# First block table from six batches' counts, first two blocks' loads in the last pair, padding behind block 9's rows

## The chip, the core and the metric

The kernel runs on one core of a Trainium2 chip. The metric is the device time of one execution in microseconds. Engines: PE (TensorE), ACT (ScalarE), DVE (VectorE), POOL (GpSimd) and SP (SyncE, which only issues transfers). Each runs its own instruction list in order; they meet at semaphores.

## What is computed

A tokenizer makes 256 image tokens for each of 8 sequences; 128 text tokens are appended, so h is 8 x 384 x 192. Then:

```
h = h + attention(layernorm(h))              # 12 heads of 64, over the 384 tokens of each sequence
x = layernorm(h)                             # 3072 tokens x 192
top2, idx = top_k(x @ Wr.T, 2)               # 8 experts
w = softmax(top2)
y_e = gelu(x @ Wi[e].T + bi[e]) @ Wo[e].T + bo[e]      # hidden width 768
out = h + sum over the two chosen e of w_e * y_e
```

## The kernel before

**Attention** runs over batches b = 0 to 7 (one sequence each) and in a batch over six steps p (two heads each, "pairs"). In step p PE makes the scores of pair p+1, projects q and k of pair p+2, multiplies pair p-1's probabilities with v (`head_pair`), and transposes pair p's probabilities. Step 0 also adds the previous batch's output rows into h and makes v. Batches 1 to 6 are a hardware loop, batch 7 stands behind it (`more=False`) and has no further scores in its last step. PE writes its products into a ring of four PSUM banks (`BankRing`): `ring.fill` waits until the bank's last reader is through, `ring.copied` until all products up to a mark have been read. ACT and DVE walk the same ring with `seen`, so a product that PE makes at another place must be passed at the same place by both.

**Routing.** In batch b the tokens of batch r = b - 1 are routed beside the attention: layernorm, logits, the two best experts (`route_choose`, step 4), masks (`route_masks`), a product that gives each row its rank within its expert (`route_rank`), weights (`route_weights`), slots (`route_slots`). POOL then scatters each of the 2 x 3 tiles of rows into `xg` ("routed_rows"), which has a region of slots for each expert (`scatter_rows`, semaphore `s_scat`). `pre[:, :, 0]` holds per partition how many rows each expert has had so far; summed over partitions by a product with `ones` it gives the counts `nxt`.

**Expert blocks.** 31 blocks (`NBLK`) of 256 rows, each of one expert. Two tables tell each block's expert (`bex`) and first row (`brow`): the first, for blocks 0 to 9 (`FIRST` = 10), is of full blocks alone and is made on DVE by `head_counts`, `head_experts`, `head_rows` from the counts of the batches routed so far; `r_blk` tells that it is ready. The second, for the rest, is made during blocks 4 and 5. Batch 7's rows are routed beside the blocks: `last_transposes` (n = 0), `last_logits` (n = 1), `last_rank` and `last_slots` (n = 3), `scatter_rows(7)` on POOL behind the weights of block 7. Each expert's region is then padded to a full block by `pad_region`, eight transfers on SP's queue; `r_end` tells that the ends are known.

In step n PE makes the hidden products of block n+1 (`hidden`, L871), transposes the rows of block n+2 (`block_transpose`, L859) and multiplies block n's hidden values with the down weights (`expert_rows`, L884 and L885). ACT makes Gelu and the high parts, DVE the low parts, the results and the address copy (L1579). Rows come by SP (`load_rows` into `xr`, two buffers, semaphore `b_load`), up weights by POOL (`load_weights` into `wu`, two buffers, `bw_load`). `weights_next(n)` loads block n+3 once block n+1's hidden products are made; `scatter_next(n)` adds block n's results into `out`.

**Order around the change.** SP: load of the down weights; wait `r_blk`, wait for the rows of batches 0 to 6, rows of blocks 0 and 1; wait `h_done`, store of h; `load_next(n)` for n = 0 to 7 (loads block n+2), with the padding behind n = 5; then a wait for the second table, all rows and all padding; the other loads. POOL in the last step of batch 7: `scatter_rows(6)`, then up weights of blocks 0 and 1, `route_rstd(7)`, `rows_scattered(6)` (which frees the row buffers for batch 7), `weights_next(-1)`. PE in that step: `head_pair` of pair 4, `route_rank(6)` with the totals, the transposes, then `head_pair` of pair 5 behind `ring.copied(B, step_made)`, output rows, first block. In SBUF, `wu`, `xr` and the other buffers of the expert stage lie over those of the attention.

## Time and profile before

| | before |
|---|---|
| median of 3 runs | 897.28 us (896.19 to 898.39) |
| the profiled execution | 899.36 us |
| its span, first to last instruction | 897.7 us |
| busy: PE, DVE, ACT, POOL | 792.4, 609.6, 515.9, 357.6 us |
| DMA moved | 110.58 MB |

A timeline row has the start in microseconds from the span's start, the time from the first to the last instruction of the row, engine, line of the kernel, operation, output tile <- input tiles, the count, and in brackets the idle time of the engine before it and what ended it. Instructions of one kind that follow each other are merged into one row. "SPq" and "DVEq" are an engine's issuing side. A landing is the time from the issue of a transfer to its last byte's semaphore. The two stretches concerned are 560 to 660 us (last batch, first blocks) and 675 to 725 us (blocks 5 to 10).

### The profile page before, as it was taken

The numbers are of one execution on the slowest core, as the hardware profiler recorded it, in microseconds if no ns is written. First come the engines' busy times: TensorE is split into PE (matmuls) and PEld (weight loads), VectorE is DVE, ScalarE is ACT, GpSimd is POOL, SyncE is SP. The second block draws the span as 40 slices with busy tenths as digits, with TensorE's granted clock in tenths as the row PEclk, the third lists the DMA queues.
The fourth block names the chain that finished last, engine by engine and source line by source line (L and its number), as shares of the span: only waits on it lengthen the run. The fifth ranks groups of instructions, "written<-read, shape, count | busy, mean of one in ns | idle before, by whom it ended". The sixth has DMA issues, their size and how long they took to land.

```text
span 897.7 us, 18953 instructions
## 1 busy us (share of the span) xinstructions
PE 792.4 (88%) x5456; PEld 652.9 (73%) x5457; DVE 609.6 (68%) x1619; ACT 515.9 (57%) x1373; POOL 357.6 (40%) x399
## 2 busy tenths in 40 slices
PE   2647999999999999999999999996898799999994
PEld 1436667777777777766766776764897699999993
DVE  0367786787787787787787788775467366666663
ACT  1424776676576576477477567571656255555551
POOL 6751322325324424423423423424146345455544
PEclk9988999999999999999999999999799799999997
DMA  5526000401400400400401500664778788888883
GB/s 150 127 70 219 9 1 1 167 2 36 167 0 35 166 0 35 166 0 35 166 0 35 166 0 30 258 269 147 258 186 249 210 210 215 221 219 219 219 206 53
DMA packets 47012, 110.58 MB, mean 123 GB/s; under 512 B 6593, under 2 KB 34082, under 8 KB 39458
## 3 DMA queue, kind: packets, MB, share of 16 engines
q0 software_dynamic: 17248, 51.38, 21.4%
q1 hardware_dynamic: 29730, 58.79, 20.7%
q8 instruction: 17, 0.28, 0.1%
q14 instruction: 17, 0.14, 0.0%
HBM read 74.27 MB, written 36.05 MB: 123 GB/s over the span
## 4 chain that ended last, share of the span: by engine, by line
PE 58%; DVE 14%; issue 9%; ACT 7%; POOL 5%; DMA 4%; SPq 1%; DVEq 0%; POOLq 0%; ACTq 0%
PE bank L871 11%; PE bank L702 7%; PE sbank L682 7%; PE sbank L884 7%; PE bank L670 6%; PE bank L710 5%; ACT pr L990 5%; PE bank L661 5%; PE bank L693 4%; POOL g L453 4%; DVE pr L1430 3%; PE sbank L885 3%; DVE nmax L1416 3%; DMA xr<-routed_rows 2%; DVE kT L1249 2%
## 5 line engine op out<-in xcount | busy, mean ns | idle before, releaser
L503 POOL TENSOR_SCALAR pr<-pr,rinv 128x384 f32<-128x384 f32 x96 | 125.1, 1313 | 303.5 <-DVE rinv L1420 290.8
L990 ACT ACTIVATE pr<-sbank,nmax 128x384 f32<-128x384 f32 x288 | 165.1, 585 | 69.0 <-DVE nmax L1416 68.8
L532 POOL DMA_INDIRECT out<-yv,dst x62 | 99.1, 1598 | 119.6 <-DVE yv L1600 90.6
L1416 DVE TENSOR_REDUCE nmax<-sbank 128x2 f32<-128x768 f32 x144 | 133.3, 953 | 17.4 <-PE sbank L682 12.4
L693 PE MATMUL bank<-ident,pr 128*128 128x128 f32 x864 | 112.7, 276 | 18.7 <-DVE kT L1249 17.8
L1103 ACT ACTIVATE hg<-bank,bi_t 128x256 f32<-128x256 f32 x186 | 77.6, 475 | 87.4 <-PE bank L871 87.3
L693 PEld LDWEIGHTS bank<-ident,pr 128*128 128x128 f32 x864 | 96.2, 140 | 31.9 <-DVE kT L1249 28.6
L871 PE MATMUL bank<-xT,wu 128*128 128x256 f32 x930 | 116.5, 284 | 1.5 <-DMA wu<-up_parts 0.8
L871 PEld LDWEIGHTS bank<-xT,wu 128*128 128x128 f32 x930 | 111.0, 191 | 5.8 <-issue 3.6
L670 PE MATMUL bank<-xb,wq 128*128 128x384 f32 x480 | 111.3, 363 | 1.8 <-DVE xb L1233 1.5
L884 PE MATMUL sbank<-wd,hT 128*128 x372 | 111.5, 368 | 1.0 <-DVE yv L1597 0.8
L1584 DVE TENSOR_TENSOR hT<-hg,hT 128x512 fp32r<-128x512 f32 x93 | 61.5, 690 | 72.5 <-ACT hT L1108 72.5
L976 ACT ACTIVATE pT<-bank 128x384 f32<-128x384 f32 x240 | 103.3, 510 | 3.9 <-PE bank L693 3.6
L682 PE MATMUL sbank<-kT,qT 64*128 64x384 f32 x864 | 101.8, 358 | 3.9 <-ACT pr L990 2.4
L702 PE MATMUL bank<-pT,v 128*64 128x384 f32 x576 | 103.5, 494 | 1.6 <-ACT pT L976 1.6
L670 PEld LDWEIGHTS bank<-xb,wq 128*128 128x128 f32 x480 | 81.6, 193 | 25.4 <-issue 23.5
L682 PEld LDWEIGHTS sbank<-kT,qT 64*128 64x128 f32 x864 | 70.9, 184 | 39.5 <-ACT pr L990 28.1
L885 PE MATMUL sbank<-wd,hT 128*128 x372 | 93.7, 252 | 0.0
L1430 DVE TENSOR_SCALAR pr<-pr,rinv 128x384 f32<-128x384 f32 x192 | 74.3, 429 | 1.7
L702 PEld LDWEIGHTS bank<-pT,v 128*64 128x64 f32 x576 | 37.4, 136 | 47.6 <-issue 44.4
L884 PEld LDWEIGHTS sbank<-wd,hT 128*128 128x128 f32 x372 | 70.7, 190 | 1.6 <-issue 1.6
L885 PEld LDWEIGHTS sbank<-wd,hT 128*128 128x128 f32 x372 | 71.9, 193 | 0.0
(208 smaller groups left out, 1123.5 us busy)
## 6 DMA issues: line engine op xcount, KB each, us to landing
wu<-up_parts POOLq DMA_DIRECT2D x32, 1152.0 KB, 6.8
up_parts<-up SPq DMA_DIRECT2D x8, 1152.0 KB, 4.2
down_parts<-down SPq DMA_DIRECT2D x8, 1152.0 KB, 6.6
xr<-routed_rows SPq DMA_DIRECT2D x32, 258.0 KB, 3.1
wd<-down_parts SPq DMA_DIRECT2D x1, 5760.0 KB, 17.5
down<-in_WoT SPq DMA_DIRECT2D x8, 576.0 KB, 5.9
wd<-down_parts SPq DMA_DIRECT2D x1, 3456.0 KB, 11.3
up<-in_WiT SPq DMA_DIRECT2D x8, 384.0 KB, 3.5
```

What stands on the lines that cost most here:

```text
L503: pool.tensor_scalar(pr[p % 2][:, hd, 0, :], pr[p % 2][:, hd, 0, :], rinv[:, p % 2, 0, hd:hd + 1], None, ALU.mult).then_inc(p_norm, 1)
L670: last = pe.matmul(bank[g][:, 0:SEQ], wq[:, w_, c0:c0 + P], xb[x_][:, kt, :], start=i == 0, stop=i == len(STACKED) - 1)
L682: last = pe.matmul(sbank[:, half + hd, 0:SEQ], qT[p % 2][a][r_, m * P:(m + 1) * P], kT[p % 2][c][r_, :], start=i == 0, stop=i == len(PARTS ...
L693: last = pe.transpose(bank[g][:, m * P:(m + 1) * P], pr[p % 2][:, hd, m, j * P:(j + 1) * P], ident[:])
L702: last = pe.matmul(bank[g][hd * DH:(hd + 1) * DH, 0:SEQ], v[:, j, n * DH:(n + 1) * DH], pT[:, hd, j, :], start=j == 0, stop=j == MT - 1)
L871: last = pe.matmul(HB[q][:, c * BR:(c + 1) * BR], wu[u][:, w_, f * P:(f + 1) * P], xT[u][x_][:, kt, :], start=k == 0, stop=k == len(STACKE ...
L884: pe.matmul(YB[j][:, 0:2 * D], hT[u][0][:, f, j * P:(j + 1) * P], parts, start=f == 0, stop=False)
L885: last = pe.matmul(YB[j][:, 0:D], hT[u][1][:, f, j * P:(j + 1) * P], high, start=False, stop=f == FT - 1)
L976: act.activation(pT[:, hd, j, :], bank[g][:, 0:SEQ], ACT.Copy).then_inc(g_free[g], 1)
L990: act.activation(pr[p % 2][:, hd, m, :], sbank[:, half + hd, 0:SEQ], ACT.Exp, bias=nmax[:, p % 2, m, hd:hd + 1], accum_out=rsum[:, p % 2, ...
L1416: dve.tensor_reduce(nmax[:, p % 2, m, :], sbank[:, half:half + 2, 0:SEQ], AX_X, ALU.max, negate=True).then_inc(s_max, 1)
L1430: dve.tensor_scalar(pr[p % 2][:, hd, m, :], pr[p % 2][:, hd, m, :], rinv[:, p % 2, m, hd:hd + 1], None, ALU.mult).then_inc(v_norm, 1)
```

## The change

- The counts for the first table are made by a product of their own (`rows_counted`) at the end of step 0 of batch 7, from six batches; `head_counts` follows there, `head_experts` at the end of step 2, `head_rows` at the end of step 4, and `r_blk` is raised in step 5 behind the copy of pair 4's result. The assertion on `FIRST` counts six batches.
- `route_rank`, `route_masks`, `route_weights` and `route_slots` of batch 6 stand in batch 7 where they stand in the other batches: masks behind the first copy of step 5, the rank product behind its transposes, weights and slots at its end. Before, masks and weights were in step 4 and rank and slots ahead of step 5's transposes.
- SP waits for the rows of six batches before it loads blocks 0 and 1. POOL loads their up weights in step 5, ahead of `scatter_rows(6)`.
- `xr` no longer lies over attention buffers.
- The eight padding transfers stand behind `load_next(7)`, the load of block 9's rows.

```diff
--- before.py
+++ after.py
@@ -39,7 +39,7 @@
 NBLK_LOADED = NBLK + 1
 FIRST = 10
 
-assert FIRST <= (2 * (NTOK - SEQ) - E * (BR - 1)) // BR
+assert FIRST <= (2 * (NTOK - 2 * SEQ) - E * (BR - 1)) // BR
 SLOTS = E * REGION + BR
 XW = 2 * P
 ROW = XW + 2
@@ -232,9 +232,9 @@
 
 
 
+        xr = [sb(ro, f"xr{u}", [P, 2, ROW]) for u in range(2)]
         mo = ExitStack()
         wu = [sb(mo, f"wu{u}", [P, 3, F], F32R) for u in range(2)]
-        xr = [sb(mo, f"xr{u}", [P, 2, ROW]) for u in range(2)]
         dst = [sb(mo, f"dst{u}", [P, 2, 2]) for u in range(2)]
         dst_next = [sb(mo, f"dst_next{u}", [P, 2, 2]) for u in range(2)]
         xT = [[sb(mo, f"xT{u}{s}", [P, 2, BR], F32R) for s in range(2)] for u in range(2)]
@@ -406,18 +406,17 @@
                 load_rows(n + 2, u)
 
             sp.wait_ge(r_blk, 1)
-            sp.wait_ge(s_scat, 16 * 2 * MT * (B - 1))
+            sp.wait_ge(s_scat, 16 * 2 * MT * (B - 2))
             for u in range(2):
                 load_rows(u, u)
             sp.wait_ge(h_done, B * MT)
             sp.dma_start(out[0:NTOK, :].rearrange("(t p) d -> p t d", p=P), h[:]).then_inc(h_out, 16)
             for n in range(FIRST - 2):
                 load_next(n, n % 2)
-                if n == 5:
-                    sp.wait_ge(s_rpad, 16)
-                    sp.wait_ge(r_end, 1)
-                    for e in range(E):
-                        pad_region(e)
+            sp.wait_ge(s_rpad, 16)
+            sp.wait_ge(r_end, 1)
+            for e in range(E):
+                pad_region(e)
 
             sp.wait_ge(r_blk, 2)
             sp.wait_ge(s_xginit, 16)
@@ -503,10 +502,20 @@
                     pool.tensor_scalar(pr[p % 2][:, hd, 0, :], pr[p % 2][:, hd, 0, :], rinv[:, p % 2, 0, hd:hd + 1], None,
                                        ALU.mult).then_inc(p_norm, 1)
 
+            def load_weights(n, u):
+                expert = pool.value_load(bex[0:1, bass.ds(n, 1)], min_val=0, max_val=E - 1)
+                pool.dma_start(wu[u][:].rearrange("p s f -> p (s f)"),
+                               up_parts[bass.ds(expert, 1), :, :].rearrange("o p c -> p (o c)")).then_inc(bw_load[u], 16)
+
             def batch(b, route, more):
                 for p in range(NPAIR):
                     if more or p + 1 < NPAIR:
                         normalise(b, p + 1)
+                    else:
+                        pool.wait_ge(s_parts, 32 * E)
+                        pool.wait_ge(r_blk, 1)
+                        for u in range(2):
+                            load_weights(u, u)
                     if route and p == 1:
                         route_rstd(b - 1)
                     if route and p == NPAIR - 1:
@@ -520,11 +529,6 @@
                 batch(b, route=True, more=True)
             batch(B - 1, route=True, more=False)
 
-            def load_weights(n, u):
-                expert = pool.value_load(bex[0:1, bass.ds(n, 1)], min_val=0, max_val=E - 1)
-                pool.dma_start(wu[u][:].rearrange("p s f -> p (s f)"),
-                               up_parts[bass.ds(expert, 1), :, :].rearrange("o p c -> p (o c)")).then_inc(bw_load[u], 16)
-
             def scatter_results(n, u):
                 for j in range(2):
                     pool.wait_ge(b_yw, 2 * n + j + 1)
@@ -542,10 +546,6 @@
                 pool.sem_inc(y_free[1 - u], 1)
                 scatter_results(n, u)
 
-            pool.wait_ge(s_parts, 32 * E)
-            pool.wait_ge(r_blk, 1)
-            for u in range(2):
-                load_weights(u, u)
             route_rstd(B - 1)
             rows_scattered(B - 2)
             weights_next(-1)
@@ -726,17 +726,17 @@
                                          start=kt == 0, stop=kt == 1)
                 last.then_inc(g_full[g], 1)
 
-            def route_rank(b, r, total=False):
+            def route_rank(b, r):
 
                 pe.wait_ge(r_masks, r + 1)
                 g = ring.fill(b)
                 pe.matmul(bank[g][:, 0:E * MT], tri[:], msum[:], start=True, stop=False)
-                last = pe.matmul(bank[g][:, 0:E * MT], ones[:], pre[:].rearrange("p e t -> p (e t)"), start=False, stop=True)
-                if total:
-                    pe.matmul(bank[g][:, E * MT:E * MT + E], ones[:], pre[:, :, MT - 1], start=True, stop=False)
-                    last = pe.matmul(bank[g][:, E * MT:E * MT + E], ones[:],
-                                     msum[:].rearrange("p (e t) -> p e t", e=E)[:, :, MT - 1], start=False, stop=True)
-                last.then_inc(g_full[g], 1)
+                pe.matmul(bank[g][:, 0:E * MT], ones[:], pre[:].rearrange("p e t -> p (e t)"), start=False, stop=True).then_inc(g_full[g], 1)
+
+            def rows_counted(b):
+                pe.wait_ge(r_slot, B - 2)
+                g = ring.fill(b)
+                pe.matmul(bank[g][:, 0:E], ones[:], pre[:, :, 0], start=True, stop=True).then_inc(g_full[g], 1)
 
 
             transpose_tokens(0, 0)
@@ -777,8 +777,6 @@
                     else:
                         head_pair(b, p - 1 if p else NPAIR - 1)
                     pair_made = ring.mark()
-                    if route and not more and p == 5:
-                        route_rank(b, b - 1, total=True)
                     if scored:
                         scores(b, p + 1, 2)
                     if projected:
@@ -795,6 +793,8 @@
                             for m in range(MT):
                                 for j in range(2):
                                     values(b, m, j)
+                        if not more:
+                            rows_counted(b)
                     elif p == 2 and route:
                         for kt in range(2):
                             route_transpose(b, b - 1, kt)
@@ -805,7 +805,7 @@
                             ring.copied(b, step_made)
                             route_logits(b)
                     elif p == 5:
-                        if route and more:
+                        if route:
                             route_rank(b, b - 1)
                         ring.skip(3)
                     step_made = ring.mark()
@@ -1030,8 +1030,6 @@
                         seen.skip()
                     else:
                         seen.passed()
-                    if route and not more and p == 5:
-                        seen.passed()
                     if made:
                         projected(b, p, 1)
                     probs_copied(b, 0, 0)
@@ -1049,6 +1047,8 @@
                             for m in range(MT):
                                 for j in range(2):
                                     values(b, m, j)
+                        if not more:
+                            seen.passed()
                     elif p == 2 and route:
                         copy_rows(b - 1)
                         for kt in range(2):
@@ -1058,11 +1058,8 @@
                             tokens(b)
                         if route:
                             logits_copied(b)
-                    elif p == 4:
-                        if route and not more:
-                            gap_exp(b - 1)
                     elif p == 5:
-                        if route and more:
+                        if route:
                             gap_exp(b - 1)
                             seen.passed()
                         seen.skip(3)
@@ -1309,9 +1306,7 @@
                 step(dve.tensor_tensor(pre[:, :, 1], pre[:, :, 0], msum3[:, :, 0], ALU.add), r)
                 dve.tensor_tensor(pre[:, :, 2], pre[:, :, 1], msum3[:, :, 1], ALU.add).then_inc(r_masks, 1)
 
-            def slots_from(product, r, total):
-                if total:
-                    dve.tensor_copy(nxt[:], product[:, E * MT:E * MT + E])
+            def slots_from(product):
                 for c in range(2):
                     last = dve.tensor_tensor(tmp[:, c, :], product[:, 0:E * MT], m01[:, c].rearrange("p e t -> p (e t)"), ALU.mult)
                 return last
@@ -1322,16 +1317,17 @@
                 step(dve.tensor_reduce(slotf[:], tmp[:].rearrange("p c (e t) -> p c t e", e=E), AX_X, ALU.add), r)
                 dve.tensor_copy(sloti[:], slotf[:]).then_inc(r_slot, 1)
 
-            def route_slots(b, r, total=False):
+            def route_slots(b, r):
 
                 g = seen.ready(b)
-                slots_from(bank[g], r, total).then_inc(g_free[g], 1)
+                slots_from(bank[g]).then_inc(g_free[g], 1)
                 seen.emptied(b, g)
                 slots_written(r)
 
             def last_slots(r):
                 dve.wait_ge(l_full, 3)
-                table_step(slots_from(sbank[:, 3, :], r, True))
+                dve.tensor_copy(nxt[:], sbank[:, 3, E * MT:E * MT + E])
+                table_step(slots_from(sbank[:, 3, :]))
                 slots_written(r)
 
             tables = [0]
@@ -1365,7 +1361,6 @@
                 table_step(dve.tensor_scalar(row_no[:], bn[:, :, 0], float(BR), None, ALU.mult))
                 table_step(dve.tensor_tensor(bexf[:, head], bexf[:, head], row_no[:, head], ALU.add))
                 table_step(dve.tensor_copy(brow[:, head], bexf[:, head]))
-                dve.engine_nop().then_inc(r_blk, 1)
 
             def blocks_done():
                 table_step(dve.tensor_scalar(done[:], finc[:], -1.0, float(FIRST), ALU.mult, ALU.add))
@@ -1493,8 +1488,8 @@
                         seen.skip()
                     else:
                         pair_copied(b, p - 1 if p else NPAIR - 1)
-                    if route and not more and p == 5:
-                        route_slots(b, r, total=True)
+                    if not more and p == 5:
+                        dve.engine_nop().then_inc(r_blk, 1)
                     if scored:
                         inverted(b, p + 1, 1)
                         row_max(b, p + 1, 2)
@@ -1509,7 +1504,7 @@
                         route_rows(r)
                     elif route and p == 4:
                         route_choose(b, r)
-                    elif route and more and p == 5:
+                    elif route and p == 5:
                         route_masks(r)
                     if scored:
                         inverted(b, p + 1, 2)
@@ -1523,7 +1518,14 @@
                             for m in range(MT):
                                 for j in range(2):
                                     values(b, m, j)
+                        if not more:
+                            g = seen.ready(b)
+                            table_step(dve.tensor_copy(nxt[:], bank[g][:, 0:E]))
+                            dve.engine_nop().then_inc(g_free[g], 1)
+                            head_counts()
                     elif p == 2:
+                        if not more:
+                            head_experts()
                         if route:
                             seen.passed()
                             seen.passed()
@@ -1536,16 +1538,12 @@
                             seen.passed()
                             seen.logits_mark = seen.mark()
                     elif p == 4:
-                        if route and not more:
-                            route_masks(r)
-                            route_weights(r)
+                        if not more:
+                            head_rows()
                     elif p == 5:
-                        if route and more:
+                        if route:
                             route_weights(r)
                             route_slots(b, r)
-                        if not more:
-                            head_counts()
-                            head_experts()
                         seen.skip(3)
 
             batch(0, route=False, more=True, first=True)
@@ -1558,7 +1556,6 @@
             highs.leave_loop()
             batch(B - 1, route=True, more=False, first=False)
             pair_copied(B, NPAIR - 1)
-            head_rows()
             blocks_done()
             for m in range(MT):
                 output_added(B, B - 1, m)
```

## Rows read from the trace of the kernel before

**Rows 1.** The page, busy tenths of 40 slices.

```profile
PE   2647999999999999999999999996898799999994
```

**Rows 2.** Timeline of PE, 564 to 708 us.

```profile
578.06 1.20 PE L693 MATMUL bank<-ident,pr 128*128 128x128 f32 x9 [0.34 <-DVE kT L1249]
...
613.41 2.16 PE L702 MATMUL bank<-pT,v 128*64 128x384 f32 x12 [0.67 <-ACT pT L976]
...
630.66 1.08 PE L859 MATMUL bank<-ident,xr 128*128 128x128 f32 x4 [8.23 <-DMA xr<-routed_rows]
...
634.15 8.82 PE L871 MATMUL bank<-xT,wu 128*128 128x256 f32 x60
...
647.21 3.78 PE L871 MATMUL bank<-xT,wu 128*128 128x256 f32 x30
...
689.11 3.68 PE L871 MATMUL bank<-xT,wu 128*128 128x256 f32 x30 [0.82 <-DMA wu<-up_parts]
701.86 1.12 PE L859 MATMUL bank<-ident,xr 128*128 128x128 f32 x4 [9.07 <-DMA xr<-routed_rows]
```

**Rows 3.** Timeline of DVE, last two pairs and block 4.

```profile
607.39 0.16 DVE L1300 TENSOR_TENSOR wts<-mx 128x3 f32<-128x3 f32 x1
...
608.47 0.17 DVE L1310 TENSOR_TENSOR pre<-pre,msum 128x8 f32<-128x8 f32 x1
...
609.39 0.56 DVE L1425 COPY oT<-bank 128x384 f32<-128x384 f32 x1
...
612.06 0.16 DVE L1350 TENSOR_SCALAR base<-eo 128x8 f32<-128x8 f32 x1
...
613.12 0.23 DVE L1357 TENSOR_TENSOR bcmp<-finc,bn 1x80 f32<-1x80 f32 x1
...
617.02 0.29 DVE L1371 TENSOR_SCALAR done<-finc 128x8 f32<-128x8 f32 x1
...
622.46 0.35 DVE L1441 TENSOR_TENSOR h<-h,bank 128x192 f32<-128x192 f32 x1 [1.60 <-PE bank L710]
...
685.14 0.25 DVE L1579 COPY dst_next<-xr 128x4 int32<-128x4 int32 x1
```

**Rows 4.** Timeline of PE, hidden products of blocks 8 and 10.

```profile
708.05 3.62 PE L871 MATMUL bank<-xT,wu 128*128 128x256 f32 x30
...
723.03 3.68 PE L871 MATMUL bank<-xT,wu 128*128 128x256 f32 x30
```

**Rows 5.** Timeline of SP, from 622 us (rows, store of h, pads).

```profile
623.00 1.59 SPq L401 DMA_DIRECT2D xr<-routed_rows  x2
...
678.48 9.45 SPq L397 DMA_DIRECT2D routed_rows<-pads  x8
689.12 67.55 SPq L401 DMA_DIRECT2D xr<-routed_rows  x9
...
694.49 16.22 SPq L401 DMA_DIRECT2D xr<-routed_rows  x2
```

**Rows 6.** Landings, by line (L525 wu, L401 xr, L397 pads); store of h.

```profile
DMA to landing us min/median/max: 5.5/6.8/10.7
...
DMA to landing us min/median/max: 2.7/3.1/12.7
...
DMA to landing us min/median/max: 3.6/9.5/10.4
...
out<-h SPq DMA_DIRECT2D x1, 2304.0 KB, 12.8
```

**Rows 7.** Timeline of POOL, up weights of block 8.

```profile
691.47 1.21 POOL L525 DMA_DIRECT2D wu<-up_parts  x1
```

**Rows 8.** Timeline of ACT, its first Gelu.

```profile
636.74 1.28 ACT L1103 ACT_TABLE_LOAD   x1 [1.62 <-PE bank L871]
```

**Rows 9.** Windows: length, PE busy, granted clock, DMA share, GB/s.

```profile
634.00:643.00 9.00, 9.00 (x65) 0.78 0.59 179
716.00:724.00 8.00, 8.00 (x65) 1.00 0.79 209
```

## The prediction

> **What bounds the kernel now.** I read the page first, then the timeline of each engine where attention hands over to the experts, then the landings of the transfers that PE waits for. PE is busy nine tenths or more of nearly every slice [rows 1]; the two dents behind the attention are the subject. In the first, PE stops after its last output rows and waits 8.23 us for the rows of block 0, whose load SP issued at 623.00 [rows 2, 5]: SP stood behind the scatter of batch 6, and the table was ready only when the last pair was over, before 617.02 [rows 3]. In the second, PE waits 9.07 us for the rows of block 8, up to 701.86 [rows 2]: their load was issued at 689.12, behind eight padding transfers [rows 5], and the slowest landing of such a load is 12.7 us where the median is 3.1 [rows 6]. Both dents are on PE's path. Behind them a block costs (723.03 - 708.05) / 2 = 7.49 us [rows 4], PE bound, so what is won before block 10 stays won.
>
> Names: T0 is the first transpose of block 0, H(n) the start of the hidden products of block n; before, T0 = 630.66, H(0) = 634.15, H(2) = 647.21, H(7) = 689.11 and H(10) = 723.03 [rows 2, 4].
>
> **Part A, the start. Removed:** the wait for table and scatter. The table now comes from batches 0 to 5, whose rows landed a batch earlier, and r_blk is raised behind the copy of pair 4's result, 609.39 + 0.56 = 609.95 [rows 3], before 617.02. SP issues the two row loads at about 611 and 612, POOL the two weight loads beside them. The loads of wu take 5.5 to 10.7 us, those of xr 2.7 to 12.7 [rows 6]; even at the upper ends they have landed by 613 + 12.7 = 626, at the medians by 620. The last add into h ends at 622.46 + 0.35 = 622.81 [rows 3], so T0 could be 622.95, 7.7 us earlier. POOL's six scatters of batch 6 now queue behind its two weight issues and a later slot list; nothing of the first ten blocks reads these rows. They must be gone before routed rows of batch 7 are written, after block 0's hidden products: cover of over 10 us.
>
> **Added in the last pair.** The rank product of batch 6 moves from ahead of the transposes to behind them, and the last pair's product waits until its bank is empty. The chain on DVE: 609.95, pT copy 0.55 to 610.5, masks 1.25 (in the trace from 607.39 to 608.47 + 0.17) to 611.75; rank 0.6; ACT's exponential behind its last copy, which ended just ahead of 613.41 and moves up with the transposes by the rank's 0.9, so about 612.5; the weights' steps and the two slot products, some 1.1, to 613.7. The product started at 613.41 behind an ACT copy [rows 2], now at 613.85: 0.4 us lost (bounds 0 and 1.5; all of masks and weights, from 607.39 up to the copy at 609.39, is 2.0 [rows 3]). The four steps of head_rows in pair 4 replace masks and weights there, while DVE waits for PE: nothing; without that cover 0.9.
>
> **Added in the first step.** One small PE product (0.25) and, on DVE, the copy and five table steps. The same five took 613.12 - 612.06 = 1.06 [rows 3], with the copy 1.25. Queued behind them are the row maxima of pair 1, and in that pair PE already waits 0.34 for DVE's kT (578.06, [rows 2]): no slack. I take 0.8 lost (bounds 0 and 1.3). head_experts in pair 2 falls into an idle stretch of DVE: nothing, or 0.2. So T0 = 622.95 + 0.4 + 0.8 = 624.15, 6.5 us earlier.
>
> **Clock.** Before, the granted clock was at its lower level, 1.2 GHz, when PE took up work again: mean 0.78 in 634 to 643 [rows 9]. T0 to H(0) took 3.49, the 60 products of blocks 0 and 1 8.82, against 3.62 for 30 at full clock [rows 2, 4]. At 2.4 GHz that is some 2.7 and 7.2, 2.4 us less. But ACT's table load of 1.28 [rows 8] and its Gelu chain of two blocks (about 3.7 each) then end last, and hold the high part of block 2's rows: 2.7 to H(0), 1.2 to its first third, 1.3 table, 7.4 for both chains, 1.4 for the high and low parts of block 2 and 0.7 of handing over make H(2) = T0 + 14.7 where it was 16.55, gain 1.85 (bounds 0 and 2.4).
>
> **Queue.** Next on SP is the store of h, 2304 KB, which took 12.8 us among other loads [rows 6]. Alone, issued at about 624.7, it lands near 634; the rows of block 2, issued at 628.3 on the same queue, come behind it, some 634.8, and are wanted at T0 + 9.65 = 633.8. Lost 0.9 (bounds 0 and 3). A = 6.5 + 1.85 - 0.9 = **7.5 us** (5 to 9). From H(2) to H(7) the order of work is as before.
>
> **Part B, the padding**, in the times of the trace of before. Block 8's load goes out about 0.7 us behind the address copy that ends at 685.39 [rows 3], at 686 instead of 689.12, and no longer behind pads; wanted at 691.8, there in time. The 0.82 wait of H(7) for weights [rows 2] goes: H(7) = 688.3. What is late next is POOL: it issues block 8's weights at 691.47 [rows 7], behind the six scatters of batch 7 and two result scatters, which the change leaves. Median landing 6.8 [rows 6]: H(8) = 698.5, H(9) = 706 if its weights (issued about 698.3) take 6.8, 709 if they take 10.7 beside the pads; I take 707.2, so transposes of block 10 are wanted at 710.8.
>
> The pads now follow block 9's load, issued at 694.49 [rows 5]. Their issues spanned 678.48 to 687.93, 9.45 for eight, 1.18 each [rows 5]; so first 695.7, last 704.8. Block 10's load waits for all of them: the new wait. A pad lands 3.6 to 10.4 after its issue, median 9.5 [rows 6]; 9.5 was measured beside the scatter of batch 7, which is over now, so I take 6: 710.8. Value load 1.1, landing 3.1: rows at 715.0, a stall of 4.2 us. From transposes to H(10) it is 7.49 - 3.62 = 3.9 at full clock and was 708.05 - 701.86 = 6.2 after a long stall [rows 2, 4]; I take 5.5. H(10) = 720.5, B = **2.5 us** (bounds: 3.6 and full clock give 716.5, so 6.5; 10.4 and 6.2 give 725.6, so -2.6). The stall of 9.07 is mostly moved two blocks on, not removed.
>
> Sum 10.0. The profiled execution took 899.36 (span 897.7, 1.7 outside), so 889.4; the median, 897.28, lies 2.1 lower: **887.3**.
>
> **Rivals.** (1) The pads are cheap once the scatter is away: they land 3.6 after issue. B = 6.5, sum 14.0, 883.3. For it: the first pad did land in 3.6; against: weights and results of the blocks share the engines. The Trainium skill, DMA: Bandwidth & Descriptors, Anatomy of one DMA, fits a transfer as 2.0 us plus its bytes over 436 GB/s; an estimate from it is 2.6 us for a pad, and the sum would be about 15. Its median landing in this trace, 9.5, speaks against that.
> (2) PE's clock is low over the first blocks all the same, since transposes with gaps precede them. The 1.85 goes: 889.2. For: it fell in the first dent; against: that dent was 8.23 us with nothing in it. The Trainium skill, TensorE: Matmul & The Clock Gate, Part 1, ties the clock to how busy PE has been recently; it leaves both open.
> (3) The pads land at their slowest (10.4): B = -2.6, sum 4.9, 892.4.
> (4) The start gains little: rank, counts, clock and store all cost their upper bounds, so A = 7.5 - 1.1 - 0.5 - 1.85 - 2.1 = 1.95, and B is 0: 895.3.
> (5) Slower: the pads are served only in what the blocks' transfers leave. In 716 to 724 these took 0.79 of the engines at 209 GB/s [rows 9]; the 0.21 left is 55 GB/s, and the eight pads (8 x 258 KB, 2.1 MB) would need 38 us, up to 734. Block 10's load waits for the last one: with A as forecast nothing is gained if that lands at 720 (15 us after its issue), and it is slower by over 0.3% beyond 723. At 724 H(10) is 724 + 4.2 + 6.2 = 734.4, the sum 7.5 - 11.4 = -3.9, 901.2. Against: once PE stalls, at 710.8, the blocks ask for nothing more, and the pads get the engines.
> That the change does not do what it says, that is, the first table holds fewer than ten full blocks is excluded by the assertion: (4608 - 2040) / 256 = 10.03.
>
> **How the numbers follow.** Forecast as summed 0.53, (1) 0.16, (2) 0.13, (3) 0.11, (4) 0.04, (5) 0.03. About 0.3%, 2.7 us, is what can be told from no change. The forecast and (1) to (3) are faster by more, 0.93, of which I give 0.01 to their edges: faster 0.92, within 0.3% 0.05, slower 0.03. Range: from just below (1) to (3), 883.0 to 892.5, leaves out under 2 in 10 with the tails of each case.
>
> **What would show it.** First issue of xr near 611, landed before the last output rows end; T0 about 1.5 us behind them; the last pair's product released by DVE's slot products, and pair 1 late by under a microsecond; full clock over blocks 0 and 1; no wait at block 8's transposes, one of about 4 us at block 10's, released by xr, with the pads' landing before it; H(8) released by wu. It is wrong if block 10 finds its rows there, if a wait for weights takes the place of either stall, or if the last batch's pairs grow by more than 1.3 us.

## The result, and the profile after

The changed kernel takes 892.41 us (median of 6 runs, 891.19 to 894.26), the kernel before, run beside it, 897.59 (6 runs, 896.19 to 898.96): ratio 0.9945, interval 0.9929 to 0.9961. That is 5.2 us less where 10.0 were forecast: the right side, half the size, and 0.1 us inside the upper end of the range. In two later jobs the same kernel came to 0.9918 (0.9899 to 0.9937) and 0.9922 (0.9903 to 0.9941), so some 6 us over the three.

The profiled execution took 891.19 us with a span of 889.4; the one of before took 899.36. It was the shortest of its six, and the one of before was longer than all six that ran beside it, so their difference of 8.2 us is more than the medians say. The page's row of PE: of the dents [rows 1], the first has become shallower (8 and 9 tenths for 6 and 8), the second only in its first slice (9 and 7 for 8 and 7).

```profile
PE   2657999999999999999999999998999799999994
```

The timeline of PE, beside [rows 2] and [rows 4] (columns as there):

```profile
577.68 1.20 PE L693 MATMUL bank<-ident,pr 128*128 128x128 f32 x9 [0.87 <-DVE kT L1246]
...
613.19 0.40 PE L733 MATMUL bank<-msum,tri 128*128 128x24 f32 x2 [0.50 <-DVE pre L1307]
...
614.67 2.16 PE L702 MATMUL bank<-pT,v 128*64 128x384 f32 x12 [0.86 <-DVE tmp L1311]
...
624.22 0.63 PE L859 MATMUL bank<-ident,xr 128*128 128x128 f32 x4 [0.49 <-issue]
...
627.29 8.67 PE L871 MATMUL bank<-xT,wu 128*128 128x256 f32 x60
...
640.26 3.83 PE L871 MATMUL bank<-xT,wu 128*128 128x256 f32 x30
...
681.52 3.82 PE L871 MATMUL bank<-xT,wu 128*128 128x256 f32 x30
...
693.17 5.96 PE L871 MATMUL bank<-xT,wu 128*128 128x256 f32 x30 [3.98 <-DMA wu<-up_parts]
...
708.85 0.66 PE L859 MATMUL bank<-ident,xr 128*128 128x128 f32 x4 [2.22 <-DMA xr<-routed_rows]
...
713.47 3.75 PE L871 MATMUL bank<-xT,wu 128*128 128x256 f32 x30
```

T0 is 624.22 (forecast 624.15; why that is luck stands further below), and the rows of block 0 are no longer what ends its wait: 0.49 us, "issue". H(2) is 640.26, 6.95 us earlier than before. H(7) comes without its 0.82 us wait. Then H(8) waits 3.98 us for weights, where before block 8's transposes waited 9.07 for rows, and block 10's transposes wait 2.22 for rows: the dent is still there, in two pieces, with other names. H(10) is 713.47, 9.56 earlier than 723.03; 20 blocks later the lead is 1.2 us smaller (below).

The timeline of DVE, beside [rows 3]. L1523 is the copy of the counts and L1350 the last of the five table steps behind it, L1420 the copy of pair 4, L1311 the slot products, L1436 the last add into h:

```profile
570.01 0.16 DVE L1523 COPY nxt<-bank 128x8 f32<-128x8 f32 x1
...
571.03 0.17 DVE L1350 TENSOR_TENSOR_SCAN finc<-ones,full 128x8 f32<-128x8 f32 x1
...
610.68 0.56 DVE L1420 COPY oT<-bank 128x384 f32<-128x384 f32 x1 [1.60 <-PE bank L702]
...
614.20 0.27 DVE L1311 TENSOR_TENSOR tmp<-bank,m 128x24 f32<-128x24 f32 x2
...
623.76 0.35 DVE L1436 TENSOR_TENSOR h<-h,bank 128x192 f32<-128x192 f32 x1 [1.60 <-PE bank L710]
```

The table work fits between the copy of v and the row maxima as costed: 570.01 to 571.20. Pair 1 waits 0.87 us for kT where it waited 0.34. The rank product stands at 613.19, behind the last mask step (L1307), the last pair's at 614.67, released by L1311.

The timeline of SP, beside [rows 5], and then the landings of the eight pads (L397: least, median, most) and of block 8's weights (L507):

```profile
612.29 1.59 SPq L401 DMA_DIRECT2D xr<-routed_rows  x2
...
627.90 59.95 SPq L401 DMA_DIRECT2D xr<-routed_rows  x8
688.67 9.71 SPq L397 DMA_DIRECT2D routed_rows<-pads  x8
705.65 33.87 SPq L401 DMA_DIRECT2D xr<-routed_rows  x6
```

```profile
DMA to landing us min/median/max: 4.8/6.6/7.4
...
DMA to landing us min/median/max: 8.2/8.2/8.2
```

The first rows go out at 612.29, 10.7 us earlier, with no scatter to wait for. The pads go out from 688.67, the last at 698.06, and land 4.8 to 7.4 us later; block 10's load follows them at 705.65. The weights of block 8 were issued at 684.73 and took 8.2. POOL's timeline shows why no earlier: six scatters of batch 7's rows and two of block 4's results stand ahead (last of these eight, then the weights):

```profile
683.73 1.57 POOL L536 DMA_INDIRECT out<-yv,dst  x1 [0.30 <-issue]
684.73 1.20 POOL L507 DMA_DIRECT2D wu<-up_parts  x1
```

### The profile page after: what moved, and what is told of

Read it like the earlier page. It is cut to its first block, busy times and chain, and to the rows that moved or that the text cites. A ratio compares the mean times of both kernels' runs of the same rounds, so it can differ in the third digit from the quotient of the medians.

```text
span 889.4 us, 18953 instructions
## 1 busy us (share of the span) xinstructions
PE 798.0 (90%) x5454; PEld 659.2 (74%) x5455; DVE 608.8 (68%) x1619; ACT 516.7 (58%) x1373; POOL 356.3 (40%) x399
## 4 chain that ended last, share of the span: by engine, by line
PE 62%; DVE 16%; ACT 8%; issue 8%; DMA 3%; POOL 2%; DVEq 1%; POOLq 0%; ACTq 0%; SPq 0%
PE bank L871 11%; PE bank L702 8%; PE sbank L682 7%; PE sbank L884 6%; PE bank L670 6%; PE bank L710 5%; PE bank L661 5%; ACT pr L990 4%; PE bank L693 4%; DVE pr L1425 3%; DVE nmax L1411 3%; PE sbank L885 3%; DVE kT L1246 2%; ACT pT L976 1%; PE bank L859 1%
## 5 line engine op out<-in xcount | busy, mean ns | idle before, releaser
L1411 DVE TENSOR_REDUCE nmax<-sbank 128x2 f32<-128x768 f32 x144 | 133.5, 953 | 16.8 <-PE sbank L682 11.8
L871 PE MATMUL bank<-xT,wu 128*128 128x256 f32 x930 | 121.4, 289 | 4.5 <-DMA wu<-up_parts 4.0
L871 PEld LDWEIGHTS bank<-xT,wu 128*128 128x128 f32 x930 | 115.5, 193 | 8.2 <-issue 6.3
L682 PEld LDWEIGHTS sbank<-kT,qT 64*128 64x128 f32 x864 | 71.4, 186 | 39.2 <-ACT pr L990 28.1
```

The costliest lines, as they stand in the source:

```text
L682: last = pe.matmul(sbank[:, half + hd, 0:SEQ], qT[p % 2][a][r_, m * P:(m + 1) * P], kT[p % 2][c][r_, :], start=i == 0, stop=i == len(PARTS ...
L871: last = pe.matmul(HB[q][:, c * BR:(c + 1) * BR], wu[u][:, w_, f * P:(f + 1) * P], xT[u][x_][:, kt, :], start=k == 0, stop=k == len(STACKE ...
L1411: dve.tensor_reduce(nmax[:, p % 2, m, :], sbank[:, half:half + 2, 0:SEQ], AX_X, ALU.max, negate=True).then_inc(s_max, 1)
```

## The experiments

The same work stands at another position in each trace: A, the start of batch 6's output rows in the last batch, lies anywhere from 557.7 to 560.4 us in the thirteen traces, in kernels with and without the change alike. So I compare stages. Each number below is a difference of two starts in the PE timeline of that kernel's trace. H(n) and T0 are as in the prediction.

| trace | A to T0 | T0 to H(2) | H(2) to H(7) | H(7) to H(10) | H(10) to H(30) |
|---|---|---|---|---|---|
| before, first | 71.4 | 16.5 | 41.9 | 33.9 | 150.2 |
| before, second | 71.5 | 16.6 | 42.9 | 33.0 | 150.6 |
| changed, first | 66.0 | 16.0 | 41.3 | 31.9 | 151.5 |
| changed, second | 64.5 | 15.5 | 41.2 | 34.3 | 151.5 |
| changed, third | 64.5 | 15.8 | 41.3 | 33.5 | 151.5 |
| start alone | 64.5 | 15.5 | 43.3 | 33.2 | 151.6 |
| padding alone | 71.8 | 16.5 | 41.0 | 35.0 | 150.4 |
| changed, wu on its old place | 64.5 | 15.4 | 40.9 | 34.2 | 150.4 |
| before, wu 64 bytes on | 72.1 | 17.5 | 42.8 | 33.6 | 151.6 |
| pads four and four | 64.5 | 15.4 | 42.2 | 30.0 | 151.6 |
| batch 7's rows later | 64.5 | 15.9 | 41.2 | 32.8 | 151.6 |
| four and four, wu's place | 66.0 | 16.1 | 42.6 | 28.4 | 150.1 |
| the same, scatters in threes | 64.6 | 15.7 | 42.4 | 24.1 | 150.5 |

**Both kernels again.** No edit.

> The kernel before once more, for a second trace. The two traces so far differ by 8.3 us of span, the medians by 5.2. Theory A (the profiled execution of before was a slow one in the stretch concerned): here one of the two dents is shorter than 8.23 and 9.07 us, or the clock is high at block 0, and block 10's hidden products start 2 to 4 us earlier than 723.0 counted from the same place in the attention. Theory B (the dents are the same in every execution, and the difference between traces lies in the attention or behind block 10): both dents within 0.5 us, and the spans differ elsewhere.

> The changed kernel once more. Theory A: stretches as in its first trace (T0 624.2, block 8's weights 3.98 us late, block 10's rows 2.22 us late), median 892.4. Theory B: the waits of the first trace vary between executions, since they hang on transfers that land under load: the wait at block 8 or 10 comes out 1 to 3 us longer, and the low clock falls on another stretch.

The kernel before took 897.80 us (12 runs), beside 898.11 for its other runs of that job; the changed one 891.63 (6 runs), ratio 0.9918. What the kernel before waits for rows from 600 to 720 us in its second trace (total, times, longest), then PE of the changed kernel at blocks 8 and 10 in its second:

```profile
PE bank L859 <- DMA xr<-routed_rows: 17.0, 2, 8.7
```

```profile
691.72 5.34 PE L871 MATMUL bank<-xT,wu 128*128 128x256 f32 x30 [3.20 <-DMA wu<-up_parts]
...
708.99 0.65 PE L859 MATMUL bank<-ident,xr 128*128 128x128 f32 x4 [3.79 <-DMA xr<-routed_rows]
...
715.19 3.75 PE L871 MATMUL bank<-xT,wu 128*128 128x256 f32 x30
```

Theory B holds: the dents of before are nearly the same in its second trace, 8.7 and 8.3 against 9.07 and 8.23, and no stage is 2 us shorter. Of the changed kernel the waits do vary: H(7) to H(10) took 34.3 where the first trace had 31.9. Block 10's rows were waited for 2.22 us in the first trace, 3.79 in the second and 3.96 in the third (below): the first one's was a lucky one.

**The change without its padding part.**

```diff
             for n in range(FIRST - 2):
                 load_next(n, n % 2)
-            sp.wait_ge(s_rpad, 16)
-            sp.wait_ge(r_end, 1)
-            for e in range(E):
-                pad_region(e)
+                if n == 5:
+                    sp.wait_ge(s_rpad, 16)
+                    sp.wait_ge(r_end, 1)
+                    for e in range(E):
+                        pad_region(e)
```

> The change without its padding part: the eight pads stand behind block 7's load again. If the start is worth 7 us and the padding 2.5 (forecast): 890 to 891 us, the 9 us wait at block 8 stays, none at block 10. If the padding part brought nothing and the start all of the 5.2: the time of the changed kernel, 892.4. If the padding part costs time: below 892.

892.54 us (6 runs), ratio to before 0.9925 (0.9905 to 0.9946). PE from block 7 to block 10 (L872 is `hidden`, L860 the transposes):

```profile
682.17 5.32 PE L872 MATMUL bank<-xT,wu 128*128 128x256 f32 x30 [1.97 <-DMA wu<-up_parts]
693.70 1.12 PE L860 MATMUL bank<-ident,xr 128*128 128x128 f32 x4 [6.20 <-DMA xr<-routed_rows]
...
700.30 3.75 PE L872 MATMUL bank<-xT,wu 128*128 128x256 f32 x30
...
715.38 3.86 PE L872 MATMUL bank<-xT,wu 128*128 128x256 f32 x30
```

The long wait is still at block 8's transposes, 6.20 us, with 1.97 at block 7's weights; block 10 waits for nothing. The whole kernel is within 1 us of the changed one (892.54 against 891.63): by the medians nearly all of the gain is the start's. By the stages H(2) to H(10) is 76.5 us here, in a single trace, and 74.5 on the mean of the changed kernel's three, so the padding part would be worth 2.0.

**The padding part alone**, in the kernel before.

```diff
             for n in range(FIRST - 2):
                 load_next(n, n % 2)
-                if n == 5:
-                    sp.wait_ge(s_rpad, 16)
-                    sp.wait_ge(r_end, 1)
-                    for e in range(E):
-                        pad_region(e)
+            sp.wait_ge(s_rpad, 16)
+            sp.wait_ge(r_end, 1)
+            for e in range(E):
+                pad_region(e)
```

> The kernel before with the pads alone moved behind block 9's load. Forecast: 2.5 us faster than before, 895.1, with a wait for block 8's weights in place of that for its rows and a short one at block 10. If the wait has only moved: 897.6. If the parts add up, this gain and that of the start alone make 5.2 together.

899.97 us (12 runs), ratio 1.0011 (0.9992 to 1.0030): no gain, and a loss of 1 us on the middle value that the interval does not tell from nothing. PE from block 7 (L870 and L858):

```profile
688.60 3.68 PE L870 MATMUL bank<-xT,wu 128*128 128x256 f32 x30
...
700.41 6.51 PE L870 MATMUL bank<-xT,wu 128*128 128x256 f32 x30 [4.18 <-DMA wu<-up_parts]
...
715.93 0.66 PE L858 MATMUL bank<-ident,xr 128*128 128x128 f32 x4 [1.67 <-DMA xr<-routed_rows]
...
723.55 1.68 PE L870 MATMUL bank<-xT,wu 128*128 128x256 f32 x13
```

The 9 us have become 4.18 at block 8's weights, products at 6.51 us instead of 3.7, as the granted clock over them is 0.53, and 1.67 at block 10's rows with a second fall (0.50 from 716.7 to 723.5), so that it takes 7.6 us from there to H(10) where 5.5 were forecast. H(2) to H(10) is 76.0 us, before 75.8 and 75.9. The time of the long wait has only moved.

**Where wu lies.** Blocks 10 to 30 take 151.5 us in each trace of the changed kernel and 150.2 and 150.6 before. The same products do it: from one start to the next on `wu`, over these blocks, it is 122 ns on the mean in place of 119 (the median is 119 in place of 114 to 117; the expectations below say 119 and 116). The granted clock is 1.00 there in both kernels. The change moves `xr` ahead of `wu`, 2 x 2064 bytes (4160 as they are placed, 4 x 1024 and 64). Two edits undo it and do it alone:

```diff
@@ changed kernel
         xr = [sb(ro, f"xr{u}", [P, 2, ROW]) for u in range(2)]
+        gap = sb(ro, "gap", [P, 240])
         mo = ExitStack()
         wu = [sb(mo, f"wu{u}", [P, 3, F], F32R) for u in range(2)]
+        gap2 = sb(mo, "gap2", [P, 16])
@@ kernel before
+        gap = sb(ro, "gap", [P, 16])
         mo = ExitStack()
         wu = [sb(mo, f"wu{u}", [P, 3, F], F32R) for u in range(2)]
+        gap2 = sb(mo, "gap2", [P, 240])
```

> The changed kernel with 960 bytes of nothing ahead of wu and 64 behind it, so that wu starts at the same place modulo 1024 bytes as in the kernel before; order of work untouched. In the changed kernel the products on wu start 119 ns apart instead of 116, and blocks 10 to 30 take 151.5 us instead of 150.4. Place theory (xr's new home moved wu off its place): back to 116 ns and 150.4, in all 1 to 2 us faster than the changed kernel, 890 to 891. Rival (it comes from the order of the blocks in the six-batch table, or from the transfers beside them): 119 ns and 151.5 stay, and so does the time.

> The kernel before with wu alone moved up by 64 bytes, all behind it by 1024. Place theory: the products on wu go from 116 to 119 ns, blocks 10 to 30 from 150.4 to 151.5 us. Rival (table or transfers): both stay.

The hidden products of blocks 10 and 30, of the changed kernel with wu back on its place, then of the kernel before with wu moved; block 30 of the changed kernel last, whose block 10 is the 713.47 above:

```profile
714.48 3.62 PE L873 MATMUL bank<-xT,wu 128*128 128x256 f32 x30
...
864.83 3.68 PE L873 MATMUL bank<-xT,wu 128*128 128x256 f32 x30
```

```profile
723.73 1.44 PE L873 MATMUL bank<-xT,wu 128*128 128x256 f32 x10
...
875.30 3.82 PE L873 MATMUL bank<-xT,wu 128*128 128x256 f32 x30
```

```profile
864.93 3.82 PE L871 MATMUL bank<-xT,wu 128*128 128x256 f32 x30
```

864.83 - 714.48 = 150.35 and 875.30 - 723.73 = 151.57; in the changed kernel 864.93 - 713.47 = 151.46. The place theory is shown both ways: 1.2 us in 20 blocks hang on 64 bytes of address, no matter which table or order. The last column of the table parts the thirteen traces in the same way: 150.1 to 150.6 in the six with `wu` on its old place, 151.5 to 151.6 in the seven without. The time of the whole kernel can't show it: 890.27 (6 runs), ratio 0.9909 (0.9887 to 0.9931), against 0.9945, 0.9918 and 0.9922. The kernel before with wu moved was run once, 901.34 us.

**Four pads behind block 7's load, four behind block 8's.**

```diff
             for n in range(FIRST - 2):
                 load_next(n, n % 2)
-            sp.wait_ge(s_rpad, 16)
-            sp.wait_ge(r_end, 1)
-            for e in range(E):
-                pad_region(e)
+                if n == 5:
+                    sp.wait_ge(s_rpad, 16)
+                    sp.wait_ge(r_end, 1)
+                    for e in range(E // 2):
+                        pad_region(e)
+                elif n == 6:
+                    for e in range(E // 2, E):
+                        pad_region(e)
```

> The changed kernel with four pads behind block 7's load and four behind block 8's, the gap of 8.4 us between two loads of SP holding four issues of 1.2 each. Theory (block 10's rows wait only because the last pad lands 17 us behind block 9's load): the wait for xr at block 10 (2.2 and 3.8 us) goes; the wait for block 8's weights stays or grows by up to 2 us, as in the run with the start alone, where pads and these weights shared the engines. Together 0 to 3 us faster than the changed kernel. Rival (the moved work only changes which wait is last, weights being late by POOL's queue): the same time.

887.82 us (6 runs), ratio 0.9882 (0.9859 to 0.9905). PE at blocks 8 to 10 (L875, L863):

```profile
692.81 6.23 PE L875 MATMUL bank<-xT,wu 128*128 128x256 f32 x30 [4.01 <-DMA wu<-up_parts]
...
706.37 0.60 PE L863 MATMUL bank<-ident,xr 128*128 128x128 f32 x4
...
710.23 3.82 PE L875 MATMUL bank<-xT,wu 128*128 128x256 f32 x30
```

No wait at block 10's transposes (706.37), 4.01 for block 8's weights. H(7) to H(10) falls from 34.3, 33.5 and 31.9 to 30.0; from A to H(10) it is 152.1 us, in the changed kernel 155.1 to 155.6, so the rival's "same time" is out. The theory holds: it was the last pad's landing, 17 us behind block 9's load, that block 10 waited for.

**Batch 7's row scatters behind block 8's weights.**

```diff
             weights_next(4)
-            scatter_rows(B - 1)
             scatter_next(4, 1, 0)
-            for n in range(5, FIRST - 3):
-                weights_next(n)
-                scatter_next(n, (n - 1) // 2, n % 2)
+            weights_next(5)
+            scatter_rows(B - 1)
+            scatter_next(5, 2, 1)
+            weights_next(6)
+            scatter_next(6, 2, 0)
```

> The changed kernel with POOL's six scatters of batch 7 behind block 4's result scatters and block 8's weights. Theory (block 8's weights are late because POOL is busy with the scatters from 674 to 684): they go out 4 us earlier, at about 680.5, the wait of 3.2 to 4 us before block 8's products goes, and block 10 then waits longer for xr, since the pads end no earlier: 2.2 to 3.8 become 5 to 7. Net 0 to 1 us. If instead the wait moves nowhere: 3 to 4 us faster.

892.35 us (6 runs), ratio 0.9934 (0.9911 to 0.9957): nothing gained that the time shows. PE (L872, L860):

```profile
687.19 3.81 PE L872 MATMUL bank<-xT,wu 128*128 128x256 f32 x30
...
700.32 5.87 PE L872 MATMUL bank<-xT,wu 128*128 128x256 f32 x30 [5.47 <-DMA wu<-up_parts]
707.65 0.66 PE L860 MATMUL bank<-ident,xr 128*128 128x128 f32 x4 [1.46 <-DMA xr<-routed_rows]
```

Block 8 starts at 687.19 without a wait; block 9's weights, now behind the scatters and beside the pads, are 5.47 us late. I had expected the wait at block 10's rows; that one shrank to 1.46. POOL's queue is as full as before, and what is late is the next block's weights.

**The split and wu's place together; and then the scatters in two threes.**

> The changed kernel a third time, to have it timed beside the next two. The stages of its traces add up to 7 to 8 us less than before, less 1.2 for the slower products on wu, so 6 to 6.5: about 891.5 where before is 897.8. If the waits of the first trace (4.0 at block 8, 2.2 at block 10) are the rule: 890. If those of the second (3.2, 3.8): 891 to 892.

> The four and four pads together with wu back on its place modulo 1024. If place and pads are two separate losses: 1.2 us below the split alone, 9 us less than the changed kernel's start gain leaves, that is 886.5. Products on wu 116 ns apart, blocks 10 to 30 150.4 us, no wait for xr at block 10, 4 us for block 8's weights. If the place matters only where transfers are heavy, the gain is gone with the pads' stall: 887.8.

> As split_wu1024, and POOL's six scatters of batch 7 in two threes, with block 4's results and block 8's weights between them. Theory (what is late at block 8 is the issue of its weights, behind 10 us of POOL's queue; with the pads gone early nothing takes that wait's place): weights go out at about 680, the 4 us wait at block 8 goes, at most 1.5 us for block 9's weights; 2.5 to 4 us faster than split_wu1024, 883. Rival (as in the run with the rows last, the wait moves to block 9's weights): same as split_wu1024.

The third has, beside the edits of the split and of wu's place:

```diff
-            def scatter_rows(r):
+            def scatter_rows(r, copies=range(2)):
...
-                for c in range(2):
+                for c in copies:
...
             weights_next(4)
-            scatter_rows(B - 1)
+            scatter_rows(B - 1, range(0, 1))
             scatter_next(4, 1, 0)
-            for n in range(5, FIRST - 3):
-                weights_next(n)
-                scatter_next(n, (n - 1) // 2, n % 2)
+            weights_next(5)
+            scatter_rows(B - 1, range(1, 2))
+            scatter_next(5, 2, 1)
+            weights_next(6)
+            scatter_next(6, 2, 0)
```

Beside a before of 899.36: changed 891.96 (6 runs), 0.9922; split and place 888.11 (4 runs), 0.9891 (0.9868 to 0.9914); with the threes **884.02** (5 runs), 0.9838 (0.9819 to 0.9856). What the changed kernel waits for in its third trace:

```profile
PE bank L859 <- DMA xr<-routed_rows: 4.0, 1, 4.0
...
PE bank L871 <- DMA wu<-up_parts: 3.3, 1, 3.3
```

PE in the last one, hidden products of blocks 7 to 10:

```profile
680.68 3.79 PE L879 MATMUL bank<-xT,wu 128*128 128x256 f32 x30 [1.44 <-DMA wu<-up_parts]
...
689.26 3.69 PE L879 MATMUL bank<-xT,wu 128*128 128x256 f32 x30 [0.18 <-issue]
...
697.23 3.59 PE L879 MATMUL bank<-xT,wu 128*128 128x256 f32 x30
...
704.80 3.69 PE L879 MATMUL bank<-xT,wu 128*128 128x256 f32 x30
```

Of the second stall 1.44 us at block 7's weights are left, and 8.6, 8.0 and 7.6 us for the three blocks instead of 7.5. Place and split do not show as a sum in the time (888.11 where 886.5 was expected, with 887.82 for the split in the job before), only in the trace, where blocks 10 to 30 take 150.1. The last kernel is 1.6% faster than before and 0.9% faster than the changed one; it came out 1.0 us above its expectation of 883.

## Why the prediction was half right

**The start: right in size.** Forecast 7.5 us up to H(2). Over the three traces A to T0 is 65.0 against 71.45 (6.45; forecast 6.5), T0 to H(2) 15.8 against 16.55 (0.8; forecast 0.95 as clock gain less store). Of the steps up to T0, the first rows go out at 612.29, the counts cost 0.53 us more wait in pair 1 (0.8 said), and the last pair's product is released by the slot products, as said. The last pair's loss did not come: the transposes ahead of that product now start sooner, so that it follows pair 4's by 6.25 us (608.42 to 614.67, traced) where before it was 6.21 (0.4 said). Rival 4 is out. That T0 of the first trace is within 0.1 us of the forecast is luck: this execution came to A 1.0 us earlier than the one of before (558.20, 559.24) and then lost 1.5 us to the clock, as told below.

**T0 to H(2): right by two errors.** In the second trace, with the clock full there, this stretch is 15.5 us, and 14.7 + 0.9 = 15.6 was forecast. But the 60 products of blocks 0 and 1 took 7.86 us where 7.2 were said, and ACT's chain, which was to end last, did not: block 2's rows were ready for the products at 638.94, T0 + 14.8, and PE came to them 0.7 us later from its own products with the down weights and the transposes of batch 7's rows. So the clock was worth 1.1 us and not 1.85. The rows of block 2 landed at 634.41, before those 60 products ended at 634.71, so the store of h cost nothing where 0.9 was said.

**The clock, rival 2, in parts.** The first trace has the lower level, 1.2 GHz, for a while at block 0, the second has not; the third has it too (0.83 in the mean of 624 to 634). Windows of the first (length, PE busy, granted clock, DMA share, GB/s), then of the second:

```profile
597.00:600.00 3.00, 2.81 (x24) 0.83 0.92 319
600.00:604.00 4.00, 4.00 (x22) 0.70 1.01 431
626.00:630.00 4.00, 3.45 (x18) 0.57 1.05 338
```

```profile
598.00:601.00 3.00, 2.82 (x27) 1.00 0.86 270
601.00:605.00 4.00, 4.00 (x32) 1.00 1.00 424
626.00:630.00 4.00, 3.53 (x30) 1.00 1.06 339
```

The low clock at block 0 accounts for 0.5 us of T0 to H(2) in the first trace and 0.3 in the third. The windows also show a fall that nobody forecast, at 599 us, in the last batch, while PE was busy in 2.81 of 3 us: the products of that stretch took 2.96 us instead of 2.16, and A to T0 is 66.0 instead of 64.5. It is in 2 of the 9 traces that have the early start and in none of the 4 without. Whether the change brings it on is open. In the 3 us just ahead of it PE was busy for 2.81, and in the same stretch of the second trace, which has no fall (597.42 to 600.42), for 2.82.

**The padding part: the wrong size.** Forecast 2.5 us up to H(10), with H(7) earlier by 0.8 inside it. H(2) to H(10) is 75.85 before and 73.2, 75.5 and 74.7 after: 1.35. H(2) to H(7) is as forecast (41.2 to 41.3, 41.1 said), H(7) to H(10) is not: 33.2 on the mean, 32.2 said. The step that failed is "9.5 was measured beside the scatter of batch 7, which is over now, so I take 6: 710.8. Value load 1.1, landing 3.1: rows at 715.0", which puts block 10's rows 26.7 us behind H(7). They landed 27.3, 28.1 and 27.8 us behind it, and the transposes of block 10 began within 0.1 us of that each time. Of the 1.0 us on the mean, 0.6 is the landing of the last pad (6.5, 6.6 and 6.7 us, where 6 was said), 0.3 the issues ahead of it (the last pad went out 16.5, 16.8 and 17.0 us behind H(7), 16.5 said) and 0.1 the load of the rows.

The step behind it, "from transposes to H(10) ... I take 5.5", took 4.6, 6.2 and 5.7 us: right on the mean, but by mixing two cases. In the second and third trace the clock fell after block 10's wait, in the first, after 2.22 us, it did not. So the 2.6 us of the first trace, which are the forecast's 2.5, are luck. In the run of the padding alone this step took 7.6 us, and that is what made the whole part worth nothing there.

A term that the sum had at nothing did not count here: the low clock over block 8, whose products took 5.96, 5.34 and 5.24 us instead of 3.8. SP sends block 9's load, the pads and block 10's load one behind the other without waiting for block 8; block 9's load goes out 5.95 us behind H(7) in each trace. So what block 8 lost only made the wait at block 10 shorter (4.2 said; 2.2, 3.8 and 4.0). It counts as soon as the pads are out of the way: in the run with four and four, H(8) to H(9) is 9.9 us and not 7.5.

Rival 1 is out: in the first trace the pads landed in 4.8 to 7.4 us, median 6.6, none in 3.6. The 2.6 us estimated from the Trainium skill (DMA: Bandwidth & Descriptors, Anatomy of one DMA) is about half of the least of these; the fit there is of transfers issued by GpSimd, the pads are SP's. Rivals 3 and 5 did not come. That rival 3's time, 892.4, was also the measured one is chance: its pads take 10.4 us, and in the three traces the slowest took 7.9.

**What no step had: wu's address.** The sentence "so what is won before block 10 stays won" was wrong by 1.2 us, as much as the padding part's whole miss. The diff's one line that moves `xr` was read as a question of what may lie over what, and costed at nothing with no row for it.

Together: 7.2 + 1.35 - 1.2 = 7.35 in the traces where 10.0 were forecast, of which 1.2 are missing by the address, 1.15 by the padding and 0.3 at the start. The three jobs' ratios say 4.9 (3.5 to 6.4), 7.4 (5.7 to 9.1) and 7.0 (5.3 to 8.7) us. The traces agree with the last two and not with the first, which the forecast was made for: what it lacks stays open. The low clock in the last batch, 1.5 us where it comes, may be a part of it.

## What to carry to other kernels

A stall that sits behind a full queue moves to the next user of the queue: before pricing the removal, list for each queue what is issued in the stretch and how long its issues and landings take, and look for gaps between due loads into which the work can be spread; here four and four pads, and scatters in threes between results and weights, with `wu` back on its place, gave some 8 us more than the change, where moving the scatters whole gave nothing and the pads whole next to nothing. Price each short stall with the clock that it may cost, and ask first whether a later wait hides it. When a term of a forecast comes out right, look whether its parts did. When buffers are moved, look at the mean distance of the instructions that read the moved ones, even if nothing of their order changed.

## What was not expected of the hardware

The products of 256 columns with weights from `wu` follow each other at 119 ns on the mean with wu on one place and at 122 ns with it 64 bytes on (modulo 1024 bytes, the rest left in place), 1.8 us in 600 products, of which 1.2 show in the time of the 20 blocks; weight loads take 188 ns in either case. No other offsets were tried, and which of the access's properties does it stays open. The clock fell to its lower level around waits of 1.67 and 1.97 us (padding alone at block 10, start alone at block 7) and stayed up over one of 2.22 (the changed kernel's first trace at block 10): the length of the wait alone does not tell. PE's granted clock fell to its lower level at 599 us, in a stretch in which PE was busy 2.81 of 3 us; ahead of it the stretch was as busy as in the traces without the fall, and what made it fall there stays open.
